# Second attention of a two-layer transformer: a redundant coordinate carries maximum and denominator, and the value product is split in three

**Trace summary.** One profiled execution on the slowest core, in us unless ns is written; L12 is line 12 of the kernel. 1 busy time (PEld: TensorE's weight loads), 2 busy tenths in 40 slices (PEclk: granted clock), 3 DMA queues, 4 the chain that ended last, 5 costly groups with the idle time before them and its releaser, 6 DMA issues. The chain is left out here.

```text
span 745.7 us, 11028 instructions; the slowest of 8 cores (719.2 to 745.7 us)
## 1 busy us (share of the span) xinstructions
PE 613.7 (82%) x3464; PEld 420.7 (56%) x3464; DVE 425.6 (57%) x1270; ACT 346.7 (46%) x755; POOL 283.4 (38%) x326
## 2 busy tenths in 40 slices
PE   4695999989999986518888987546999999999796
PEld 1464656646666643506777876525555555556585
DVE  5069757966889953686333443377576655222323
ACT  2643568657756668653333433256222222233642
POOL 6000222322334349115546554200334565664351
PEclk9868899999999999558989899856899999999898
DMA  4202000200110330511111115318100000000000
GB/s 98 56 4 54 1 1 1 58 1 2 23 36 1 122 131 0 136 40 33 40 34 43 37 40 33 100 35 301 67 1 0 1 0 2 0 1 1 0 1 7
DMA packets 19930, 28.69 MB, mean 38 GB/s; under 512 B 2370, under 2 KB 14148, under 8 KB 19108
## 3 DMA queue, kind: packets, MB, share of 16 engines
q1 hardware_dynamic: 17380, 22.89, 10.8%
q0 software_dynamic: 2496, 5.12, 3.4%
HBM read 20.07 MB, written 3.74 MB: 32 GB/s over the span
## 5 line engine op out<-in xcount | busy, mean ns | idle before, releaser
L651 DVE CUSTOM_DVE_ANT_0 ps<-ps,const 128x384 f32<-128x384 f32 (+1 forms) x256 | 133.5, 563 | 33.3 <-PE ps L492 32.5
L600 ACT ACTIVATE a_probs<-ps 128x384 f32<-128x384 f32 (+1 forms) x256 | 110.4, 484 | 67.2 <-PE ps L510 66.1
L1544 POOL TENSOR_TENSOR a_total<-a_total,a_probs 128x512 f32<-128x512 f32 (+1 forms) x64 | 77.4, 1209 | 60.1 <-ACT a_probs L1674 59.6
L510 PE MATMUL ps<-a_q_st,a_k_own 128*128 128x384 f32 (+1 forms) x256 | 93.9, 388 | 5.1 <-DVE a_row_max L651 5.0
L1674 ACT ACTIVATE a_probs<-ps 128x512 f32<-128x512 f32 x72 | 41.3, 574 | 121.3 <-PE ps L1608 95.4
L492 PE MATMUL ps<-a_k_own,a_q_st 128*128 128x384 f32 (+1 forms) x256 | 88.9, 369 | 9.5 <-DMA a_k_own<-a_k_st 4.8
L431 POOL TENSOR_SCALAR_AFFINE_SELECT a_probs<-a_probs 128x512 f32<-128x512 f32 x60 | 40.1, 668 | 129.6 <-ACT a_probs L600 129.6
L1621 PE MATMUL ps<-a_probs,x 128*128 128x512 f32 (+1 forms) x144 | 70.6, 574 | 0.0
L510 PEld LDWEIGHTS ps<-a_q_st,a_k_own 128*128 128x128 f32 x256 | 47.9, 192 | 38.8 <-ACT a_probs L600 25.8
L1706 DVE TENSOR_REDUCE a_row_max<-ps 128x1 f32<-128x512 f32 (+3 forms) x80 | 47.5, 607 | 37.2 <-PE ps L1584 24.0
L435 POOL TENSOR_SCALAR_AFFINE_SELECT a_probs<-a_probs 128x512 f32<-128x512 f32 x60 | 38.6, 643 | 70.6 <-ACT a_probs L600 70.6
(11 more groups left out here) (299 smaller groups left out, 1298.0 us busy)
## 6 DMA issues: line engine op xcount, KB each, us to landing
f_w<-in_ffn SPq DMA_DIRECT2D x2, 3328.0 KB, 19.6
a_k_own<-a_k_st SPq DMA_DIRECT2D x16, 256.0 KB, 4.4
f_raw<-in_w SPq DMA_DIRECT2D x2, 2048.0 KB, 14.3
f_rows<-z_rows SPq DMA_DIRECT2D x8, 256.0 KB, 5.3
x<-in_x SPq DMA_DIRECT2D x4, 256.0 KB, 7.2
x_rows<-x SPq DMA_DIRECT2D x2, 512.0 KB, 4.0
f_x_in<-x_rows,f_source POOLq DMA_INDIRECT x39
z_rows<-f_out,f_target POOLq DMA_INDIRECT x39
```

Source lines behind the costliest of these rows:

```text
L510: nc.tensor.matmul(ps[:, score_bank(u), (lo - kb + 1) * P:(hi_t - kb + 2) * P], k_own[:, b, a, kb * P:(kb + 1) * P], q_st[:, g % QB0, lo * ...
L600: nc.scalar.activation(probs[:, (g * T + kb) % PB0, a, cols], ps[:, score_bank(u), cols], ACT.Exp, scale=SCALE0).then_inc(s_exp, 1)
L651: nc.vector.tensor_tensor_reduce(out=sc, in0=sc, in1=chip.const[:, CONST_MASK + (lo - t + 1) * P:CONST_MASK + (hi_t - t + 2) * P], scale=1 ...
L1544: nc.gpsimd.tensor_tensor(sums, sums, probs[:, u % NPB, lo:], ALU.add).then_inc(s_total, 1)
```

**Timings so far.**

- time, median of 3: 746.95 us (746.69 to 747.16)
- profiled execution's own time: 747.48 us
- span of its slowest core: 745.7 us
- spans of the 8 cores: 719.2 to 745.7 us
- TensorE matmul busy (PE): 613.7 us, 82%
- VectorE busy (DVE): 425.6 us, 57%
- ScalarE busy (ACT): 346.7 us, 46%
- GpSimd busy (POOL): 283.4 us, 38%
- second attention's matmul with the value rows, L1621: 70.6 us in 144 records

**Reference program.**

```python
x = L0_attn_x                                            # (1, 2048, 128) float32
x = _layernorm(x + _L0_attn_ref(...))
x = _layernorm(x + _L0_ffn_ref(...))
x = _layernorm(x + _L1_attn_ref(x, wq, wk, wv, wo))      # 16 heads of 64, causal
x = _layernorm(x + _L1_ffn_ref(...))

def _L1_attn_ref(x, wq, wk, wv, wo):
    q, k, v = (proj(wq), proj(wk), proj(wv))
    scores = jnp.einsum('bhqd,bhkd->bhqk', q, k) * scale
    scores = jnp.where(causal, scores, -jnp.inf)
    probs = jax.nn.softmax(scores, axis=-1)
    out = jnp.einsum('bhqk,bhkd->bhqd', probs, v)
    return jnp.einsum('bse,he->bsh', out.transpose(0, 2, 1, 3).reshape(B, S, 1024), wo)

def _layernorm(x, axis=-1, eps=1e-05):
    m = jnp.mean(x, axis=axis, keepdims=True)
    v = jnp.var(x, axis=axis, keepdims=True)
    return (x - m) / jnp.sqrt(v + eps)
```

**Change tried.**

- A constant may be added to a coordinate of every column, since a row sums to zero. So coordinate 0 of every key weight is subtracted from the others (four VectorE operations while the first experts run), which leaves coordinate 0 of qk free; the row x gets 1 in its coordinate 0 there.
- The negated maxima go into row 0 of qk by one copy a chunk, after four matmuls of one output row. The shift tile and the fourth matmul of a unit go.
- The value rows are split into rows_hi and rows_lo (four ScalarE copies, four VectorE subtractions, put among the preparation of qk). ScalarE writes each exponential twice, as float32r and as float32; GpSimd subtracts the two. The value product is three float32r matmuls, three units behind.
- Coordinate 0 of the mixed rows is then the denominator: GpSimd no longer sums. VectorE copies that row of PSUM to SBUF, and a matmul of one row of ones spreads it. The first row of wv is subtracted from all its rows, by a copy read from memory ahead of the last experts' weights.
- Buffers: x_lo lies over xT, rows_lo over x, out over rows_hi; the high parts of the probabilities have 5 buffers, the low parts 4, the raw ones 2. The denominator's place in the order moves.

```diff
+    def vector(self, dve, part):                          # Attention1Weights
...
+            nc.vector.tensor_copy(self.wk_first[:, :], self.wk[:, :, 0]).then_inc(self.s_wk, 1)
...
+        nc.vector.tensor_tensor(self.wk[:, pairs, :], self.wk[:, pairs, :],
+                                self.wk_first[:, pairs].unsqueeze(2).to_broadcast([P, PAIRS1 // 4, E]), ALU.subtract).then_inc(self.s_wk, 1)
...
-        dividing = turn > 0 and kt == min(DENOMINATOR_AT, ORDER1[turn] * CHUNK_TILES + 1)
+        dividing = u == last_unit(divided) + SUMS_BEHIND1 + 1
...
-SUMS_BEHIND1 = 2
+SUMS_BEHIND1 = 3
...
+        NPB, NLOW, NRAW = 5, 4, 2
...
             def _(sp):
+                sp.wait_ge(s_own, 2)
+                sp.dma_start(wv_first, io["wv1"][0:1, :].to_broadcast([P, H1 * D1])).then_inc(s_first, 16)
                 later.sync(sp)
...
             def _(pool):
+                nc.gpsimd.memset(chip.x[:, :, 0:1], 1.0).then_inc(s_ones, 1)
...
                     pool.wait_ge(s_exp, u + 1)
-                        nc.gpsimd.tensor_tensor(sums, sums, probs[:, u % NPB, lo:], ALU.add).then_inc(s_total, 1)
+                    if u >= NLOW:
+                        pool.wait_ge(s_pv, u + 1 - NLOW)
+                    nc.gpsimd.tensor_tensor(p_lo[:, u % NLOW, lo:], probs[:, u % NRAW, lo:], p_hi[:, u % NPB, lo:].bitcast(F32), ALU.subtract).then_inc(s_p_lo, 1)
                     if u == OWNERS_AT:
                         later.gpsimd(pool)
...
             def _(pe):
-                        nc.tensor.transpose(ps[0:BLOCKS1, DEN_BANK, 0:P // 2].bitcast(BF16), neg_max[:, n % SHIFTS1, :], ident_bf[:, :]).then_inc(s_negT, 1)
+                        for b in range(BLOCKS1):
+                            last = nc.tensor.matmul(ps[0:1, DEN_BANK, b * P:(b + 1) * P], neg_max[:, n % SHIFTS1, b:b + 1], ident_bf[:, :], start=True, stop=True)
+                        last.then_inc(s_negT, 1)
...
-                        product(nc, to[:, lo:], x_hi[:, tile(kt)], x_lo[:, tile(kt)], hi, low, stop=False)
-                        last = nc.tensor.matmul(to[:, lo:], ones_bf[:, :], shift[:, m % SHIFTS1, :, :].rearrange("p b q -> p (b q)")[:, lo:],
-                                                start=False, stop=not masked)
+                        last = product(nc, to[:, lo:], x_hi[:, tile(kt)], x_lo[:, tile(kt)], hi, low, stop=not masked)
...
-                        nc.tensor.matmul(ps[:, MIX_BANK + m % 2, lo:], chip.x[:, kt, :], probs[:, n % NPB, lo:], start=kt == 0,
-                                         stop=n == last_unit(m), skip_group_check=True).then_inc(s_pv, 1)
+                        nc.tensor.matmul(to, rows_hi[:, kt, :], p_hi[:, slot, lo:], start=kt == 0, stop=False, skip_group_check=True)
+                        nc.tensor.matmul(to, rows_lo[:, kt, :], p_hi[:, slot, lo:], start=False, stop=False, skip_group_check=True)
+                        pe.wait_ge(s_p_lo, n + 1)
+                        nc.tensor.matmul(to, rows_hi[:, kt, :], p_lo[:, n % NLOW, lo:], start=False, stop=n == last_unit(m), skip_group_check=True).then_inc(s_pv, 1)
...
-                        pe.wait_ge(s_total, last_unit(n) + 1)
+                        pe.wait_ge(s_den_sb, n + 1)
...
-                        nc.tensor.matmul(ps[:, DEN_BANK, :], ones, total[:, n % 2, :], start=True, stop=True).then_inc(s_den, 1)
+                        nc.tensor.matmul(ps[:, DEN_BANK, :], ones[0:1, :], den[:, n % 2, :], start=True, stop=True).then_inc(s_den, 1)
...
             def _(act):
+                        nc.scalar.activation(rows_hi[:, n * TB:(n + 1) * TB, :], chip.x[:, n * TB:(n + 1) * TB, :], ACT.Copy).then_inc(s_rhi, 1)
...
-                        act.wait_ge(s_total, u + 1 - NPB)
-                    nc.scalar.activation(probs[:, u % NPB, lo:], ps[:, SCORE_BANK + u % SCORE_BANKS, lo:], ACT.Exp, scale=SCALE1).then_inc(s_exp, 1)
+                    if u >= NRAW:
+                        act.wait_ge(s_p_lo, u + 1 - NRAW)
+                    nc.scalar.activation(p_hi[:, u % NPB, lo:], ps[:, SCORE_BANK + u % SCORE_BANKS, lo:], ACT.Exp, scale=SCALE1)
+                    nc.scalar.activation(probs[:, u % NRAW, lo:], ps[:, SCORE_BANK + u % SCORE_BANKS, lo:], ACT.Exp, scale=SCALE1).then_inc(s_exp, 1)
...
             def _(dve):
+                        nc.vector.tensor_tensor(rows_lo[:, tiles, :], chip.x[:, tiles, :], rows_hi[:, tiles, :].bitcast(F32), ALU.subtract).then_inc(s_rlo, 1)
...
-                        nc.vector.tensor_tensor(shift[0:BLOCKS1, n % SHIFTS1, :, :], negT.unsqueeze(1).to_broadcast(wide),
-                                                chip.const[0:BLOCKS1, CONST_IDENT:CONST_IDENT + BLOCKS1].unsqueeze(2).to_broadcast(wide),
-                                                ALU.mult).then_inc(s_shift, 1)
+                        nc.vector.tensor_copy(flat(qk_hi[:, :, :, :])[0:1, cols], ps[0:1, DEN_BANK, :]).then_inc(s_shift, 1)
...
+                    elif what == "sums" and n == last_unit(UNITS1[n][0]):
...
+                        dve.wait_ge(s_pv, n + 1)
...
+                        nc.vector.tensor_copy(den[:, m % 2, :], ps[0:1, MIX_BANK + m % 2, :]).then_inc(s_den_sb, 1)
```

More of the change, by code:

```diff
@@ L53 @@
 CONST_LOK = 769
+CONST_FIRST = CONST_IDENT
+CONST_REST = CONST_MASK + 2 * P
 CONST_COUNT = 770
@@ L93, in __init__ @@
         sb = lambda name, shape, dt=F32: ctx.enter_context(nc.sbuf_tensor(name, shape, dt))
+        self.x_at = -(-nc.sbuf_base // 32) * 32
         self.x = sb("x", [P, T, E])
         self.y = sb("y", [P, T, E])
+        self.xT_at = -(-nc.sbuf_base // 32) * 32
         self.xT = sb("xT", [P, S])
@@ L107, in __init__, with over @@
         self.ident = self.const[:, CONST_IDENT:CONST_IDENT + P]
+    def over(self, name, shape, dt, at):
+        return self.nc.alloc_sbuf_tensor_at(name, shape, dt, offset=at)
     def sem(self, name):
@@ L153 @@
 GATES_AT = 3
+WK_AT = (9, 11, 13, 15)
 SOURCE, OWNER, TARGET = 1, 2, 3
@@ L1075, in copied @@
                     act.wait_ge(s_xT_ps, c + 1)
-                    nc.scalar.activation(chip.xT[:, c % NC * BANK:(c % NC + 1) * BANK], ps[:, c % NC, :], ACT.Copy).then_inc(s_xT, 1)
+                    to = chip.xT[:, c % NC * BANK:(c % NC + 1) * BANK]
+                    if c < NC:
+                        nc.scalar.activation(to, ps[:, c, :], ACT.Copy).then_inc(s_xT, 1)
+                    else:
+                        nc.scalar.activation(to, ps[:, c % NC, :], ACT.Identity, scale=chip.const[:, CONST_REST:CONST_REST + 1],
+                                             bias=chip.const[:, CONST_FIRST:CONST_FIRST + 1]).then_inc(s_xT, 1)
                 nc.scalar.activation(chip.ln_std[:, EARLY:T], chip.ln_mv[:, EARLY:T, 1], ACT.Sqrt, bias=chip.eps[:, 0:1]).then_inc(s_std, 1)
@@ L1290, in _ @@
                         mark(n + 2)
+                    if n in WK_AT:
+                        weights.vector(dve, WK_AT.index(n))
                 for c in range(NC):
@@ L1350, in layer1_steps @@
     steps += maxima[:given] + [("shift", 0)]
-    shifts = 1
+    shifts, divided = 1, 0
     for u, (turn, kt) in enumerate(UNITS1):
@@ L1356, in layer1_steps @@
             shifts += 1
-        dividing = turn > 0 and kt == min(DENOMINATOR_AT, ORDER1[turn] * CHUNK_TILES + 1)
+        dividing = u == last_unit(divided) + SUMS_BEHIND1 + 1
         if dividing:
-            steps.append(("denominator", turn - 1))
+            steps.append(("denominator", divided))
+            divided += 1
         soon = range(turn + 1, min(turn + SHIFTS1, CHUNKS1))
@@ L1374, in layer1_steps @@
     steps += [("sums", u) for u in range(len(UNITS1) - SUMS_BEHIND1, len(UNITS1))]
-    steps += [("denominator", CHUNKS1 - 1)] + [("mix", n) for n in range(sum(what == "mix" for what, _ in steps), CHUNKS1)]
+    steps += [("denominator", n) for n in range(divided, CHUNKS1)] + [("mix", n) for n in range(sum(what == "mix" for what, _ in steps), CHUNKS1)]
     return steps
-SUMS_BEHIND1 = 2
+SUMS_BEHIND1 = 3
 SHIFTS1 = 3
@@ L1382 @@
 OWNERS_AT = 30
-DENOMINATOR_AT = 2
 N1, K1, F1 = 32, 4, 96
@@ L1400, in __init__ @@
         self.wv, self.wo = sb("wv", [P, H1 * D1]), sb("wo", [P, PAIRS1, E])
-        self.s_load, self.s_wqk = chip.sem("a1_load"), chip.sem("a1_wqk")
+        self.wk_first = sb("wk_first", [P, PAIRS1])
+        self.s_load, self.s_wk, self.s_wqk = chip.sem("a1_load"), chip.sem("a1_wk"), chip.sem("a1_wqk")
     def sync(self, sp):
@@ L1414, in heads_of @@
         return slice(first, first + 7, 2)
+    def vector(self, dve, part):
+        nc = self.chip.nc
+        if part == 0:
+            dve.wait_ge(self.s_load, 64)
+            nc.vector.tensor_copy(self.wk_first[:, :], self.wk[:, :, 0]).then_inc(self.s_wk, 1)
+            dve.wait_ge(self.s_wk, 1)
+        pairs = slice(part * PAIRS1 // 4, (part + 1) * PAIRS1 // 4)
+        nc.vector.tensor_tensor(self.wk[:, pairs, :], self.wk[:, pairs, :],
```

(116 more changed lines are left out.)

**After the run.** Change in run time: -1.6%.

The changed kernel takes 735.53 us (733.5 to 737.6) where the kernel before took 747.06: 11.5 us less, a ratio of 0.984 (0.981 to 0.988). The profiled execution took 733.5 us; its slowest core is again core 3, with a span of 731.3 us.

What follows compares the result with a forecast made beforehand. The prediction took TensorE to bound the second attention: 26.6 us saved by shorter units, less 9.5 us given back, leaves 17 us saved. It forecast 730 us, range 723 to 739, with chance 0.92 of faster.

Steps and rivals of the forecast that it cites:

- a unit fall from 1.80 to 1.41 us: Second attention, TensorE: six float32r matmuls a unit, 0.39 us less; 26.6 us over 64 full and 8 half units.
- the other engines idle late in the attention: Second attention, units without "rows": TensorE busy for all of 20 us at full clock while VectorE, ScalarE and GpSimd idle.
- in the early chunks VectorE's reduces keep the units from closing up fully: 2 us: Early chunks of the second attention: VectorE's reduces keep units from following one another closely, giving back 2 us.
- two exponentials and GpSimd's subtraction close to the pace late, 2 us: Late units: exponentials (1.20 us) and subtraction (1.28) near 1.41, two raw buffers, the owners' cast stopping GpSimd; 2 us back.
- strongest way to a slower kernel: Exponentials, subtraction and two raw buffers stall TensorE; half the units at half clock, about 765 us; chance of slower 0.05.
- The preparation: Before the attention: busy VectorE (8.35 of 10 us) gets four more subtractions, giving back about 1.5 us.
- the end of the chain: At the end: a second exponential of 0.60 us, last value matmul and denominator copy give back about 2 us.
- narrow matmuls of the maxima: Matmuls of one output row for the maxima on TensorE, claimed to cost 2 us.
- the late pace: Late units: two exponentials and GpSimd's subtraction come close to 1.41 us a unit, giving back 2 us.
- the term of VectorE: Early chunks: VectorE's reduces keep the units from closing up fully, giving back 2 us.

**Why the prediction was right in direction and too high in size.**

The forecast was 730 us (723 to 739), 17 us saved; measured were 735.5, 11.5 saved.

- **Main cause: a unit of TensorE's loop (one key tile of one chunk) is shorter, and TensorE sets the pace of the loop.** The forecast had a unit fall from 1.80 to 1.41 us; the last ten full units fell from 1.79 to 1.39 us each, and the loop of 72 units from 156.2 to 141.8 us. Both halves bear it out. With the fourth matmul of a unit taken out of the kernel before and nothing else, the time was 735.1 us and a unit 1.55 us. With the value product of the changed kernel put back to plain float32 it was 741.9 us and a unit 1.56 us, so the split is worth 6.4 us of the time. The forecast called the other engines idle late in the attention of the kernel before; in the 20 us it went by they were busy for 4.4 (VectorE), 5.8 (ScalarE) and 12.0 us (GpSimd), but TensorE did not wait for them there.
- **Float32 against float32r.** The float32 product took 0.86 us of a unit in the kernel before (1.80 less four matmuls of 0.23 to 0.24), a float32r matmul of the same shape 0.23. The Trainium skill, "FP8 and Floating Point Precision", section TensorE Precision Notes, states that true float32 takes four passes through the array; the trace agrees nearly, with 0.86 us against four times 0.23, which is 0.92.
- **The step that was mis-sized: "in the early chunks VectorE's reduces keep the units from closing up fully: 2 us".** It named the right engine but only one of its jobs, and only the early chunks. The reciprocal of the denominators, 3.36 us a chunk, stands on VectorE in front of the maxima that TensorE needs for the next chunks. With shorter units less of it is hidden: copies in its place took 5.2 us of TensorE's waits away in the kernel before (5.9 to 0.7) and 8.4 in the changed one (10.5 to 2.1). In all TensorE's waits for VectorE rose from 5.9 to 10.5 us, and after a wait of 2.2 us the clock fell to half. In place of 2 us that is 4.6 us of waits and some 2.9 of clock. With a copy in place of every reciprocal the loop falls by 12.1 us in the changed kernel, by 6.6 in the kernel before (the times by 13.9 and 9.5): 5.5 us of the loop's expected gain went to the reciprocals. The price of the clock is an estimate from the changed kernel with only the first reciprocal replaced: no core's clock fell within the loop, and the loop took 138.3 instead of 141.8 us, with the waits at 9.9 instead of 10.5.
- **It is the amount of VectorE's work and not the new copy's place.** With the denominator's copy moved to ScalarE the waits summed to 11.4 us and the time was 734.6, no clear difference.
- **The step that did not happen: two exponentials and GpSimd's subtraction close to the pace late, 2 us.** ScalarE waited for GpSimd 2.2 us in the whole loop (2.7 before), and late units ran at 1.39 us. The forecast's strongest way to a slower kernel stood on this too: that this loop stalls TensorE until half the units run at half clock, about 765 us. A half clock did come, but behind VectorE and for some 7 us.
- **The smaller terms.** The preparation gave back 0.8 us instead of 1.5, the end of the chain 1.4 instead of 2. The four narrow matmuls of the maxima cost 1.2 us over seven chunks (2.2 from start to start at the full clock, against 1.0 for the one transpose) instead of 2. Not in the sum was the denominator's matmul, which grew from 0.80 to 1.05 us a chunk, 1.8 us in all.
- **Where luck came in.** Four terms (preparation, end of the chain, narrow matmuls, the late pace) were too high by 4.1 us together. That covers most of the 5.5 us by which the term of VectorE was too low, so that the time came as near as it did is in part luck.
- **What stays open.** A unit is 0.40 us shorter late in the loop, and 0.38 to 0.39 where it holds a matmul and reduce for the maxima (2.03 to 1.64 us). 0.39 us times 64 full units and 0.2 times 8 half ones are 26.6 us. Less 4.6 of waits, 2.9 of clock, 1.2 and 1.8 of matmuls, 16.1 remain; the loop saved 14.4. The last 1.7 us were not found. And why the clock fell behind this wait and not behind one of 2.1 to 2.3 us on seven of the eight cores before, the runs do not show.

**What to carry to other kernels.**

When the engine that sets the pace gets shorter work, look at the long operation of another engine that stands in order ahead of something the pace-setter needs: its cost can grow, even if its duration doesn't. Here the reciprocals of 3.36 us, one a chunk, went from 6.6 to 12.1 us of the loop, and a copy moved to another engine made no clear difference to the time, since the same engine's next result became the wait. Price such an operation by making it cheap in both kernels; the difference of the two savings is what the change lost to it.

**What the runs showed of the hardware.**

- In the changed kernel TensorE's idle stretch of 2.2 us was followed by half the clock for some 7 us; over 10 us that take it in, the granted clock was 0.66 to 0.76 on the six cores whose loop took 141 to 143 us. A stretch of much the same length did not always do it: in the kernel before, one of 2.1 to 2.3 us left the clock at 1.00 on seven of the eight cores, and with the value product in float32 one of 1.9 to 2.0 us left it there on five. The Trainium skill, "TensorE: Matmul & The Clock Gate", Part 1, states that the throttled clock is the default and activity releases it; the trace agrees in that the clock fell behind the idle stretch and came back at 553 us while TensorE was busy.
- VectorE's reciprocal of 128 x 512 float32 took 3.36 us, a copy of the same shape 0.69 us.
- A float32 matmul with a single contraction row and 512 columns took 1.05 us from start to start, more than the 0.80 of one with 128 rows: fewer rows did not make it shorter.
